# Rows of C read from their SBUF partition instead of from a copy in DRAM

**Profile.** The page is one execution under the profiler, slowest core; times in us unless marked ns, Lnnn a source line. Parts: engine busy times, 40 slices in busy tenths (PEclk is TensorE's granted clock), DMA queues, the critical chain, the costliest instruction groups (busy, mean ns, idle before and its releaser), DMA issues.

```text
span 149.8 us, 3911 instructions; the slowest of 8 cores (147.2 to 149.8 us)
## 1 busy us (share of the span) xinstructions
PE 136.3 (91%) x1585; PEld 111.3 (74%) x1585; DVE 119.8 (80%) x213; ACT 89.6 (60%) x221; POOL 64.0 (43%) x59
## 2 busy tenths in 40 slices
PE   6689999999999999999996875958999999999991
PEld 2277877779977979978685554647688888998990
DVE  0745898479559778678978899799999999999963
ACT  3233698251550850444538995999999999950201
POOL 8000644703733247310000150414799899998000
PEclk9969999999999999999999999999999999999999
DMA  4687600000000000000000031008722065000001
GB/s 87 120 218 120 125 18 2 4 0 7 0 4 4 0 4 4 4 0 4 0 4 0 0 104 44 0 26 214 237 92 72 22 188 144 1 0 0 0 18 52
DMA packets 8049, 7.29 MB, mean 49 GB/s; under 512 B 2496, under 2 KB 5728, under 8 KB 8032
## 3 DMA queue, kind: packets, MB, share of 16 engines
q1 hardware_dynamic: 7888, 6.99, 18.6%
q10 hardware_dynamic: 144, 0.07, 0.2%
HBM read 6.76 MB, written 0.29 MB: 47 GB/s over the span
## 4 chain that ended last, share of the span: by engine, by line
PE 72%; DVE 14%; ACT 5%; issue 4%; DMA 2%; DVEq 0%
PE PS L520 18%; PE PS L686 11%; PE PS L720 7%; PE PS L557 3%; PE PS L473 3%; PE PS L483 3%; PE PS L563 3%; DMA xin<-in_L_attn_a_x 2%; DVE arena L1426 2%; PE PS L405 2%; PE PS L716 2%; ACT work L934 1%; PE PS L457 1%; PE PS L502 1%; PE PS L641 1%
## 5 line engine op out<-in xcount | busy, mean ns | idle before, releaser
L1146 POOL TENSOR_TENSOR arena<-arena,c_ring 128x1024 f32<-128x1024 f32 x15 | 35.1, 2362 | 14.9 <-DVE arena L1426 14.0
L1426 DVE TENSOR_TENSOR_SCAN arena<-arena,PS 128x1024 f32<-128x1024 f32 x16 | 35.9, 2277 | 0.7 <-PE PS L686 0.6
L520 PEld LDWEIGHTS PS<-work 64*64 64x64 f32 x832 | 27.2, 133 | 4.7 <-issue 4.2
L520 PE MATMUL PS<-work 64*64 64x72 f32 x832 | 29.1, 224 | 0.1
L1008 ACT ACTIVATE arena<-delta_all,negA 128x255 f32<-128x255 f32 x64 | 26.4, 492 | 0.0
L1119 POOL TENSOR_TENSOR work<-work 128x576 f32<-128x576 f32 (+1 forms) x12 | 14.7, 1228 | 27.1 <-DVE work L1256 20.8
L686 PE MATMUL PS<-arena 128*128 128x256 f32 x80 | 19.0, 384 | 0.2 <-DVE arena L1426 0.2
L686 PEld LDWEIGHTS PS<-arena 128*128 128x128 f32 x80 | 14.4, 190 | 3.0 <-issue 1.3
L829 ACT ACTIVATE work<-work 128x576 f32<-128x576 f32 (+1 forms) x12 | 7.3, 608 | 12.0 <-DVE work L1264 7.9
L829 ACT ACTIVATE arena<-PS 128x512 f32<-128x512 f32 (+1 forms) x12 | 8.9, 746 | 8.7 <-PE PS L720 6.3
L720 PE MATMUL PS<-tb,arena 128*128 128x128 f32 x112 | 13.9, 273 | 0.2 <-POOL arena L1146 0.2
(11 more groups left out here) (188 smaller groups left out, 251.2 us busy)
## 6 DMA issues: line engine op xcount, KB each, us to landing
c_ring<-c_dram SPq DMA_DIRECT2D x16, 256.0 KB, 3.7
df<-in_dft SPq DMA_DIRECT2D x1, 320.0 KB, 3.4
xin<-in_L_attn_a_x SPq DMA_DIRECT2D x2, 128.0 KB, 3.7
win<-in_L_attn_b_W_in SPq DMA_DIRECT2D x1, 256.0 KB, 6.1
convw_b<-in_L_attn_b_conv_w SPq DMA_DIRECT2D x1, 256.0 KB, 6.7
xT<-in_xT SPq DMA_DIRECT2D x2, 128.0 KB, 4.0
out_x<-m_xn SPq DMA_DIRECT2D x2, 128.0 KB, 1.8
wqkv<-in_L_attn_a_W_attn SPq DMA_DIRECT2D x1, 192.0 KB, 4.3
```

The lines of the kernel that those rows point to most:

```text
L520: mm = pe.matmul(pairs(b)[h, q, c0:ZC], lhs[b][h, q, 0:NL], rhs[b][h, q, c0:ZC], start=True, stop=True)
L1146: pool.tensor_tensor(hc[b][:, k % 2].rearrange("p d n t -> p d (n t)"), hst[b][:, k % 2].rearrange("p d n t -> p d (n t)"), c_ring[b][:, k ...
L1426: dve.tensor_tensor_scan(flat(hst[b][:, k % 2]), flat(dA[b][:, k % 2]), flat(driven(b)), 0.0, ALU.mult, ALU.add).then_inc(E["h_ready"][b], 1)
```

**Timings so far.**

| | before |
|---|---|
| time, median of 3 runs | 150.16 us (149.8 to 150.96) |
| the profiled execution, its time | 151.57 us |
| its span on the slowest core (core 2) | 149.8 us (all cores 147.2 to 149.8) |
| mean granted TensorE clock of the cores | 0.989 to 1.000 |
| PE, DVE, ACT, POOL busy | 91%, 80%, 60%, 43% of the span |
| chain that ended last | PE 72%, DVE 14%, ACT 5%, issue 4%, DMA 2% |
| 16 reads into c_ring, 256 KB each | 3.0 / 3.7 / 5.8 us to landing (min / median / max) |
| 2 stores to c_dram, 16 KB each | 1.4 us to landing |
| 16 scans (DVE L1426) | 2.28 us each, first start 93.3, last 136.7 us |
| 15 products with C (POOL L1146) | 2.36 us each, first start 95.7, last 135.6 us |

**Task.**

```python
x_dbl = x_conv @ W_x
delta, Bm, Cm = split(x_dbl, [DT_RANK, DT_RANK + D_STATE])     # 64, 16, 16 columns
deltaA = exp(einsum('bld,dn->bldn', delta, A))
dBu = delta[..., None] * Bm[:, :, None, :] * u[..., None]
def step(state, inp):                                          # over the 256 time steps
    dA_t, dBu_t, C_t = inp
    state = dA_t * state + dBu_t
    y_t = einsum('bdn,bn->bd', state, C_t)                     # the sum over 16 states
    return state, y_t
```

**Modification.** SyncE no longer stores C to DRAM. For each unit it issues two transfers in place of one; each reads one row of c_rows from the one partition that holds it, 128 times, into the 128 partitions of the slot. The two raise the slot's semaphore together, so its readers wait for twice the count.

```diff
 ORDER = {
     "SP": """
-        write_c/0 read_c.0/0 read_c.1/0 write_c/1 read_c.0/1 read_c.2/1 read_c.1/1 read_c.2/0 read_c.3/0
-        read_c.5/0 read_c.4/0 read_c.3/1 read_c.6/0 read_c.6/1 read_c.4/1 read_c.7/0 read_c.7/1 read_c.5/1
+        read_c.0/0 read_c.1/0 read_c.0/1 read_c.2/1 read_c.1/1 read_c.2/0 read_c.3/0 read_c.5/0 read_c.4/0
+        read_c.3/1 read_c.6/0 read_c.6/1 read_c.4/1 read_c.7/0 read_c.7/1 read_c.5/1
     """,
...
-        c_dram = nc.dram_tensor("c_dram", [B, NS, T], F32, kind="Internal").ap()
...
-            def write_c(b, _):
-                sp.wait_ge(S["bc_hi"], 2 * b + 2)
-                sp.dma_start(c_dram[b], c_rows[b][C0:C0 + NS, :]).then_inc(E["c_written"][b], 16)
-
             def read_c(b, k):
                 if k == 0:
-                    sp.wait_ge(E["c_written"][b], 16)
+                    sp.wait_ge(S["bc_hi"], 2 * b + 2)
                 if k >= SLOTS:
                     sp.wait_ge(E["hc_ready"][b], k - SLOTS + 1)
-                sp.dma_start(c_ring[b][:, k % SLOTS, :, :], c_dram[b, NQ * k:NQ * (k + 1), :].rearrange("(a n) t -> a n t", a=1)
-                             .broadcast_to([P, NQ, T])).then_inc(c_in[b][k % SLOTS], 16)
+                for n in range(NQ):
+                    row = C0 + NQ * k + n
+                    sp.dma_start(c_ring[b][:, k % SLOTS, n, :], c_rows[b][row:row + 1, :].unsqueeze(1)
+                                 .broadcast_to([1, P, T])).then_inc(c_in[b][k % SLOTS], 16)
...
             def times_c(b, k):
                 pool.wait_ge(E["h_ready"][b], k + 1)
-                pool.wait_ge(c_in[b][k % SLOTS], 16 * (k // SLOTS + 1))
+                pool.wait_ge(c_in[b][k % SLOTS], 16 * NQ * (k // SLOTS + 1))
...
             def last_times_c(b, k):
                 dve.wait_ge(E["h_ready"][b], k + 1)
-                dve.wait_ge(c_in[b][k % SLOTS], 16 * (k // SLOTS + 1))
+                dve.wait_ge(c_in[b][k % SLOTS], 16 * NQ * (k // SLOTS + 1))
```

More of the change, by code:

```diff
@@ L333, in hybrid_layer_kernel @@
         often = """N_ps N_max N_exp NT_ps NT_out NT_out_v Y_ready Yc_ready sq_ps S_ready G_ready cube_ps L_ps L_max L_sub L_exp
-            LT_ps LT_out c_written b_ps dA_ready diag_ready gdiag_ready dBu_ready h_ready hc_ready last_hc sum_ps""".split()
+            LT_ps LT_out b_ps dA_ready diag_ready gdiag_ready dBu_ready h_ready hc_ready last_hc sum_ps""".split()
         E = {n: [sem(f"{n}{b}") for b in range(B)] for n in often}
@@ L371, in _ @@
                 sp.dma_start(xT[b][:, :], xt[b]).then_inc(I["xT_in"], 16)
-            def write_c(b, _):
-                sp.wait_ge(S["bc_hi"], 2 * b + 2)
-                sp.dma_start(c_dram[b], c_rows[b][C0:C0 + NS, :]).then_inc(E["c_written"][b], 16)
             def read_c(b, k):
                 if k == 0:
-                    sp.wait_ge(E["c_written"][b], 16)
+                    sp.wait_ge(S["bc_hi"], 2 * b + 2)
                 if k >= SLOTS:
                     sp.wait_ge(E["hc_ready"][b], k - SLOTS + 1)
-                sp.dma_start(c_ring[b][:, k % SLOTS, :, :], c_dram[b, NQ * k:NQ * (k + 1), :].rearrange("(a n) t -> a n t", a=1)
-                             .broadcast_to([P, NQ, T])).then_inc(c_in[b][k % SLOTS], 16)
-            steps = {"write_c": write_c, "read_c": read_c}
+                for n in range(NQ):
+                    row = C0 + NQ * k + n
+                    sp.dma_start(c_ring[b][:, k % SLOTS, n, :], c_rows[b][row:row + 1, :].unsqueeze(1)
+                                 .broadcast_to([1, P, T])).then_inc(c_in[b][k % SLOTS], 16)
+            steps = {"read_c": read_c}
             for step, b, n in steps_of("SP"):
```

**Effect.** New time over old: 1.565, so slower.

| | before | after |
|---|---|---|
| median time | 150.56 us (149.8 to 155.97, 4 runs) | 235.15 us (234.56 to 235.84, 4 runs) |
| ratio to before, 95% interval | | 1.565 (1.555 to 1.575) |
| span of the profiled execution | 149.8 us | 232.9 us |

The kernel is 56% slower, all 8 cores alike (spans of 231.6 to 232.9 us). The 155.97 us run of the kernel before was in the chip's slower state and is left out of the ratio; the other three have a median of 150.16 us. The page of the kernel after: busy time, and two of the lines over 40 slices of 5.8 us each.

A forecast was written before the change was run, and what follows sets the result against it. The prediction took the C row transfers from single partitions to bound the kernel: issue at 85.8 us, 2 for start and landing and 154 of transfers gave 241.4 us, then 17 to the end, about 258 us, range 195 to 300.

The forecast's parts named there:

- the stream: The transfers of C's rows from single partitions into the C ring; claimed to become the path, last entry at 241.4 us.
- The removed store: Store of C to DRAM and its wait: taking them away moves first reads about 1.4 us earlier and buys nothing.
- The rate: Reads of C rows: one partition feeds the queue at about one DMA engine's rate, 27.3 GB/s.
- The length of the stream: Transfers of C for all 16 units: 4.19 MB / 27.3 GB/s = 154 us, where the consumers took about 54 us.
- one partition at a time: Reads of C rows: all sixteen DMA engines pull at a single partition at once, giving 154 us for all units.
- The first read: Start of the C row transfers: issue counted at 85.8 us, plus 2 us for start and landing.
- The tail: From the last ring entry to the end: 17 us, against 18.8 us before, with TensorE already caught up.
- The rival: Reads of C rows: sixteen engines read one partition as freely as HBM, 0.5 us a row; kernel stays at 150 us; 14%.

**Why the prediction was right, but for two of its terms.**

**The cause.** The kernel got slower because each row of C is now fetched 128 times out of the one SBUF partition that holds it, and the group of four neighbouring partitions around it gives all sixteen DMA engines together only 27 GB/s. The 4.19 MB of C then take 128.5 us from the first issue (83.38 us) to the last landing (211.91 us), where the kernel before needed about 54 us from its first read (87.2 us) to its last product with C (done at 141.0 us), so the transfers set the time. That sixteen engines on one partition would get about 27 GB/s, and that the stream would become the path, was forecast, and the runs bear it out. With the same transfers reading 128 different partitions the kernel took 149.93 us, that is the time before the change. With the rows taken from four groups of four partitions in turn it took 188.64 us, with all rows in one group 262.16 us, against 235.15 us for the change itself. Bytes, packets and destination are the same in all four.

**The removed store.** The prediction held the store to DRAM and its wait, 1.4 us, to be off the path and worth nothing. Right: the kernel without the store whose reads take 128 partitions each is 1.0009 of the kernel before (0.9974 to 1.0044).

**The rate: right, and in part by luck.** The prediction took the rate of one partition to be that of one DMA engine, 27.3 GB/s, and took that figure from the highest of 40 slices of a DMA view, 437 GB/s, divided by 16. No run shows a reason why a partition should give what one engine can move. The figure was misread too: 27.3 GB/s is just one packet of 2 KB counted in a slice of 0.075 us, and over 88.5 to 90.5 us, with slices of 0.05 us, the same view peaks at 533 GB/s. The median packet of those reads took 0.084 us, so an engine moved 24 GB/s, and the same sum with it gives 172 us. What was measured from one group, 131,072 B / 4.81 us = 27.2 GB/s, lies nearer the misread figure.

**The length of the stream, over-sized.** The prediction took 154 us for all 16 units, as if no two transfers ever overlapped. The step that failed is "one partition at a time": where one transfer is from one group of four partitions and the next from another, engines that finish early go on in the second group while the others are still in the first. At eight of the nine such changes the last transfer before the change landed after 1.6 to 3.2 us in place of 4.8, and the stream took 128.5 us with its start and last landing, not 156. With all rows in one group these overlaps went away, and the stream took 155.8 us, from 83.44 to 239.22 us. That term, 27 us, is more than the whole miss of 23 us (258 predicted, 235 measured); three smaller ones give 4 us back. The first read was issued 2.4 us earlier than counted (83.4, not 85.8 us), the tail was 4.0 us longer, and the prediction counted a span and gave it as the time, which is about 2 us longer (235.15 against 232.9 us).

The port rule of the Trainium skill (SBUF — State Buffer, section "Door 1: The DMA port swizzle"), which the prediction had cited for the 27 GB/s, says more than was used of it: the port is chosen by bits of the partition number, so that 64 to 67, 68 to 71, 72 to 75 and 76 to 79 lie on four ports, each with about 27 GB/s. The trace agrees with both parts, 27.2 GB/s in one group and 57 GB/s, about twice that, where the groups take turns.

**The tail, under-sized.** From the last landing to the end 17 us were counted and 21.0 us were measured. The way to the end leads through the first of GpSimd's last three products (2.3 us) and from there through TensorE's last sums; the other two products run beside these. TensorE does them at a lower clock: it had been idle for most of the stretch before, and the clock it was granted had fallen. The windows of the kernel after show it (PE, PEld, DVE, ACT, POOL busy, then the granted clock, the DMA share and GB/s).

```profile
180.00:200.00 20.00, 6.45 (x32) 5.90 (x32) 2.70 (x2) 0.60 (x1) 4.65 (x2) 0.61 0.77 37
200.00:220.00 20.00, 5.58 (x21) 4.92 (x22) 3.10 (x2) 0.00 (x0) 6.96 (x3) 0.57 0.41 19
220.00:233.00 13.00, 9.74 (x73) 9.09 (x71) 6.90 (x28) 1.61 (x5) 0.00 (x0) 1.00 0.07 20
```

```profile
214.40:216.40 2.00, 1.98 (x9) 1.98 (x10) 1.90 (x1) 0.00 (x0) 2.00 (x1) 0.50 0.00 0
216.40:219.00 2.60, 2.60 (x9) 2.12 (x9) 0.39 (x1) 0.00 (x0) 2.59 (x2) 0.50 0.00 0
219.00:221.00 2.00, 2.00 (x10) 1.70 (x10) 0.03 (x1) 0.00 (x0) 0.00 (x0) 0.91 0.00 0
```

0.57 is a mixture of the two levels; from 214.4 to 219 us it is the lower one alone (1.2 GHz, 0.5 of full speed). The steps of the chain at either level, first in the kernel before, then after, as start, us, what:

```profile
134.77 0.86 PE PS L735 x4
135.63 0.44 PE PS L743 x4
136.07 1.73 PE PS L716 x8
137.80 0.86 PE PS L735 x4
138.66 0.87 PE PS L720 x8
```

```profile
214.42 1.97 PE PS L717 x8
216.39 1.71 PE PS L732 x4
218.10 0.85 PE PS L740 x4
218.95 1.99 PE PS L713 x8
220.94 0.86 PE PS L732 x4
```

The lines of the kernel after are three numbers lower. The same eight matrix products took 1.97 us in place of 0.87, the next four 1.71 in place of 0.86, the next 0.85 in place of 0.44, and the next eight, at the end of which the clock rose, 1.99 in place of 1.73. That is 2.6 of the 4 us. From there to the end both kernels take 12.0 us. So at full clock the tail would have been 18.4 us, my sum from these rows. The other 1.4 us are the prediction's: it took 1.8 us off the 18.8 us of the kernel before because TensorE would have caught up, and only 0.4 of them were there.

**The rival.** The prediction gave 14% to sixteen engines reading one partition as freely as DRAM, which would have left the kernel at 150 us. The 0.49 us that one packet took, against 0.046 us for the same packet with the rows spread over all partitions, rules it out.

**What to carry to other kernels.**

To lay one SBUF row on all partitions by DMA, count the bytes that leave the source's group of partitions, not the bytes in total: 128 KB took 4.8 us here, although all sixteen engines took part. A small copy in DRAM, 1.4 us and off the path in this kernel, was far the better source. If rows must be read straight from SBUF, spread them so that transfers which follow each other read different groups: that alone was worth 46 us here, and was still not enough. Whether reading from all four groups within one transfer would be quick enough was not run. A busy DMA share of 0.8 with few GB/s is the mark of such a shared source in a profile.

**What the runs showed of the hardware beyond that.**

- The limit belongs to a group of four neighbouring partitions, not to one partition: different rows of one group took turns (4.4 to 5.2 us a transfer), those of four groups in turn overlapped (1.9 to 2.9 us, 2.3 in the mean).
- SyncE could run only three or four such transfers ahead; then an issue took as long as a transfer, 4.8 us within one group, where the first two had taken 0.53 and 0.60 us.
- Halving the size of the reads from DRAM, with the same bytes in all, made the kernel 1.1% slower (0.8% to 1.5%): they landed after 5.7 us in place of 3.7.
